# A graph layer's edge loop: row-fetched tiles in every fourth chunk instead of every seventh, TensorE's program written out, one half chunk left out

## The chip, the cores and the metric

The kernel runs on one core of a Trainium2 chip. The metric is the device time of one execution in microseconds. The engines are TensorE (PE), VectorE (DVE), ScalarE (ACT), GpSimd (POOL) and SyncE (SP); SP, ACT and POOL also issue DMAs, and POOL's are indirect ones (gathers).

## What is computed

One message-passing layer over N = 6250 nodes with 128 features and E = 200000 edges sorted by destination, with 64 features an edge, all in float32:

```python
h = relu(layernorm(x))
msg_in   = concat([h[src], h[dst], e])                    # 128 + 128 + 64
messages = silu(msg_in @ w1 + b1) @ w2 + b2
messages = messages * sigmoid(msg_in @ wg + bg)
agg = segment_sum(messages, dst) / max(degree, 1)
out = x + silu(concat([h, agg]) @ wu + bu)
```

## The kernel before

**Tables first.** The products of h with the node parts of w1 and wg are made once for each node: src_table and dst_table in DRAM, 256 wide (w1 part and gate part side by side). Nodes go in 49 tiles of 128 and 13 quads of tiles. PE makes the products, ACT (source) or DVE (destination) moves them to staging buffers, a ring of four, and SP stores them (store_tables, L206). own_to_rows makes h @ wu + bu ("own rows") of nine quads before the edge loop; the tenth to thirteenth go into free z banks at the end of it. DVE splits the biases into bf16 parts for the bias products, checks that each chunk's destinations lie in a window of 64 nodes, and writes a flag (flag_i) that every engine reads before it takes the branch `windowed`.

**The edge loop.** Edges go in 196 chunks of 1024 (8 tiles of 128), each in two halves of four tiles. The last chunk repeats 704 edges of the one before; these are masked out, so its first half holds only repeated ones, but is still computed. Of each half:

- PE, z_products (L956): lhs (64 rows of edge features over 64 rows that mark the node of the window) times rhs (edge weights over 64 rows of dst_table), into PSUM zp.
- DVE, z_add (L833): adds the gathered src_table rows (gath). ACT, sigmoids (L769). DVE, a_mul (L846): the silu. PE, transposes (L945). ACT, transposed (L762): copies the transposed activations. PE, bias and w2_products (L426, L965). DVE, gate (L855). PE, add_messages (L978, L982): sums of messages into the window, in PSUM sum_p; once a chunk DVE adds that to the node sums (add_window, L866).
- Once a chunk: DVE hot_rows (L808) and hot_cols (L815) make the marks of the two one-hot matrices, counts (L822) the degrees.

**What sets the order.** Every engine's program is an order written by hand, with semaphore waits. PE's order in its loop is z_products(s), transposes(s - 1), add_messages(s - 2), w2_products(s - 1); it is a run-time loop (Fori) over pairs of chunks, all other engines' programs are written out. zp, mp, sig and msg have two buffers, one for each half; lhs and rhs two, one for each chunk; gath has four (RING).

**Who fetches the source rows.** POOL issues one indirect gather for each tile of 128 edges (gathers, L721, L718), and may run up to four chunks ahead of z_add. In every seventh chunk (SPAN) the last tile is not gathered: its 128 rows of 1 KB are fetched by one plain DMA each (fetch_rows, L643), 64 from SP's queue and 64 from ACT's, spread over the seven chunks before. For each row the queue computes an address from a register and issues (L657); after each 16 rows it loads 16 indices into registers (L654). ACT puts its rows between sigmoids(s) and the next transposed copy.

**SP's order, once a chunk** (load, L676): wait until z_products of the chunk two before are done, issue the loads of destination rows (L665) and edge features (L667), load the window's base from base_i into a register (L670), issue the load of 64 rows of dst_table (L673), then its share of the fetched rows.

**After the loop,** update_* computes the shares, silu and output, quad by quad; POOL adds x (L626) and SP stores.

## Time and profile before

| | us |
|---|---|
| median of 3 runs | 2028.58 (2026.45 to 2029.75) |
| the profiled execution's own time | 2029.59 |
| its span in the profile | 2027.8 |
| busy PE / DVE / POOL / ACT | 1830.0 / 1517.2 / 1472.6 / 668.1 |

The profile is of one execution. The page gives busy time by engine, the chain of work that ended last with its shares of the span, and groups of instructions; "issue" is time in which an engine waited for nothing that the profile shows. Issuing DMAs and register work are not counted as busy, so SP has no busy time at all there: its queue is seen only in the timeline (marked SPq, as ACTq for ACT's) and in its own waits.

### The profile page before, as it was taken

Reading aid. Unit: us, or ns where it says so; the run is one execution under the profiler, and the core shown is the slowest. Engines: PE = TensorE matmul, PEld = TensorE weight load, DVE = VectorE, ACT = ScalarE, POOL = GpSimd, SP = SyncE. Lnnn points to the kernel's source line nnn. Section 1 sums busy time; section 2 is a strip of 40 time slices with the busy share of each in tenths; the row PEclk is TensorE's granted clock in tenths of the full one; section 3 lists DMA queues with packets and bytes.
Section 4 is the critical chain, followed back from the end, with each engine's and each line's share of the span. In section 5 each row is a group of like instructions: output and inputs, shape, how many; then the busy total and the mean of one; then the engine's idle time right before and its main releaser. Section 6 shows DMA issues by size and latency. Waiting matters only on the chain.

```text
span 2027.8 us, 46968 instructions
## 1 busy us (share of the span) xinstructions
PE 1830.0 (90%) x12291; PEld 1651.0 (81%) x12291; DVE 1517.2 (75%) x2418; ACT 668.1 (33%) x846; POOL 1472.6 (73%) x1562
## 2 busy tenths in 40 slices
PE   7699999999989998888999999899898889898897
PEld 6589998888888888777888888788787888788787
DVE  6578887777777777777787777777777777777775
ACT  5233333333333333333333333333333333333333
POOL 0767777777777777777777777777777777777773
PEclk8899999999999999999999999999999999999999
DMA  8767777666666666666666666666667666666662
GB/s 266 228 155 178 176 177 170 166 165 166 169 172 168 161 170 166 171 168 167 169 165 167 167 170 170 167 165 167 168 162 171 173 164 167 164 169 170 168 163 80
DMA packets 155409, 343.88 MB, mean 170 GB/s; under 512 B 38598, under 2 KB 80644, under 8 KB 155236
## 3 DMA queue, kind: packets, MB, share of 16 engines
q0 software_dynamic: 73680, 201.29, 39.4%
q1 hardware_dynamic: 74532, 137.44, 26.0%
q10 hardware_dynamic: 7024, 3.68, 0.8%
q14 instruction: 166, 1.36, 0.2%
q8 instruction: 7, 0.11, 0.0%
HBM read 326.25 MB, written 16.00 MB: 169 GB/s over the span
## 4 chain that ended last, share of the span: by engine, by line
POOL 49%; PE 19%; issue 17%; DMA 8%; DVE 5%; ACTq 1%; ACT 0%; POOLq 0%; DVEq 0%
POOL gath L718 48%; DMA gath<-src_table,idx 8%; PE zp L956 6%; PE mp L965 3%; PE sum_p L978 3%; DVE zp L833 2%; PE mp L945 2%; PE zp L432 1%; PE mp L426 1%; DVE lhs L808 1%; DVE acts L846 1%; POOL gath L626 1%; PE sum_p L982 0%; PE mp L481 0%; ACTq L195 0%
## 5 line engine op out<-in xcount | busy, mean ns | idle before, releaser
L718 POOL DMA_INDIRECT gath<-src_table,idx x1535 | 1454.8, 948 | 523.2 <-issue 447.1
L956 PE MATMUL zp<-rhs,lhs 128*128 128x256 f32 x3136 | 756.5, 385 | 3.5 <-issue 3.5
L833 DVE TENSOR_TENSOR zp<-zp,gath 128x1024 f32<-128x1024 f32 x392 | 474.5, 1211 | 259.8 <-DMA gath<-src_table,idx 205.4
L956 PEld LDWEIGHTS zp<-rhs,lhs 128*128 128x128 f32 x3136 | 578.7, 195 | 68.4 <-issue 3.6
L762 ACT COPY aT<-mp 128x512 f32<-128x512 f32 x392 | 229.4, 585 | 1044.4 <-PE mp L945 1023.0
L769 ACT ACTIVATE sig<-zp 128x1024 f32<-128x1024 f32 x392 | 401.9, 1025 | 236.6 <-DVE zp L833 232.1
L965 PEld LDWEIGHTS mp<-w_square,aT 128*128 128x128 f32 x3136 | 433.1, 200 | 11.4
L965 PE MATMUL mp<-w_square,aT 128*128 128x128 f32 x3136 | 431.7, 283 | 0.0
L978 PE MATMUL sum_p<-hot,msgs 128*128 128x64 f32 x3136 | 400.2, 271 | 0.0
L945 PE MATMUL mp<-ident,acts 128*128 128x128 f32 x1568 | 247.4, 281 | 157.7 <-DVE acts L846 157.5
L978 PEld LDWEIGHTS sum_p<-hot,msgs 128*128 128x128 f32 x3136 | 387.9, 195 | 0.0
L945 PEld LDWEIGHTS mp<-ident,acts 128*128 128x128 f32 x1568 | 179.7, 141 | 245.8 <-DVE acts L846 221.0
L855 DVE TENSOR_TENSOR msgs<-mp,sig 128x512 f32<-128x512 f32 x392 | 271.1, 692 | 83.0 <-PE mp L965 73.8
L846 DVE TENSOR_TENSOR acts<-zp,sig 128x512 f32<-128x512 f32 x392 | 266.5, 680 | 1.1 <-ACT sig L769 1.1
L808 DVE TENSOR_SCALAR_CACHE_REDUCE lhs<-lhs,own_node 64x1024 f32<-64x1024 uint16 x196 | 250.6, 1278 | 8.0 <-issue 1.7
L815 DVE TENSOR_TENSOR hot<-fixed,drel 128x512 f32<-128x512 f32 x196 | 135.6, 692 | 114.4 <-PE sum_p L982 111.3
L426 PE MATMUL mp<-b_parts,ones_bf 128*128 128x512 bf16 x401 | 159.6, 398 | 12.7 <-DVE b_parts L419 6.3
L982 PE MATMUL sum_p<-count,ones 128*128 128x64 f32 x392 | 79.5, 286 | 0.0
L982 PEld LDWEIGHTS sum_p<-count,ones 128*128 128x128 f32 x392 | 63.0, 202 | 0.0
L426 PEld LDWEIGHTS mp<-b_parts,ones_bf 128*128 128x128 bf16 x401 | 49.7, 124 | 15.8 <-ACT aT L762 8.0
L866 DVE TENSOR_TENSOR sums<-sums,sum_p 128x128 f32 x196 | 54.5, 278 | 1.9 <-PE sum_p L982 1.9
L432 PE MATMUL zp<-w_node,hT 128*128 128x256 f32 x196 | 46.8, 391 | 3.1 <-DVE msgs L391 0.8
(91 smaller groups left out, 336.3 us busy)
## 6 DMA issues: line engine op xcount, KB each, us to landing
lhs<-in_dst_rows SPq DMA_DIRECT2D x196, 256.0 KB
lhs<-in_e_ch SPq DMA_DIRECT2D x196, 256.0 KB
direct<-src_table SPq DMA_DIRECT2D x1792, 1.0 KB
direct<-src_table ACTq DMA_DIRECT2D x1792, 1.0 KB
gath<-src_table,idx POOLq DMA_INDIRECT x1535
rhs<-dst_table SPq DMA_DIRECT2D x196, 64.0 KB
src_table<-gath SPq DMA_DIRECT2D x12, 512.0 KB, 3.3
dst_table<-sig SPq DMA_DIRECT2D x6, 512.0 KB, 4.6
```

Of the source, the lines that this page charges most:

```text
L426: nc.tensor.matmul(to, ones_bf[:, :], b_parts[:, which, 0:width // D, :].rearrange("p t d -> p (t d)"), start=True, stop=True, skip_group_ ...
L718: return pool.indirect_dma_start(out=to, out_offset=None, in_=table[:, :], in_offset=bass.IndirectOffsetOnAxis(ap=index, axis=0))
L762: nc.scalar.copy(act_T[s % 2][:, :], mp[s % 2][:, :]).then_inc(aT_done, 1)
L769: nc.scalar.activation(sig[s % 2][:, :, :].rearrange("p t c -> p (t c)"), zp[s % 2][:, :], ACT.Sigmoid).then_inc(sig_done, 1)
L808: nc.vector.tensor_scalar(lhs[k][WINDOW:P, :], dst_row[k].bitcast(u16)[:, 0::2], own_node[WINDOW:P, c:c + 1], None, ALU.is_equal, ALU.add, ...
L833: last = nc.vector.tensor_tensor(z[:, 0:tiles, :], z[:, 0:tiles, :], gath[c % RING][:, b * HALF:b * HALF + tiles, :], ALU.add)
L846: nc.vector.tensor_tensor(act_in[b], zp[b][:, :].rearrange("p (t c) -> p t c", t=HALF)[:, :, 0:D], sig[b][:, :, 0:D], ALU.mult).then_inc(a ...
L855: nc.vector.tensor_tensor(msg[b], mp[b][:, :].rearrange("p (t c) -> p t c", t=HALF), sig[b][:, :, D:2 * D], ALU.mult).then_inc(msg_done, 1)
L945: last = nc.tensor.transpose(mp[b][:, t * P:(t + 1) * P], act_in[b][:, t, :], ident[:, :])
L956: last = nc.tensor.matmul(zp[b][:, t * 2 * D:(t + 1) * 2 * D], lhs[k][:, e0:e0 + P], rhs[k][:, :], start=(t % 2 == 0), stop=True, skip_gro ...
L965: last = nc.tensor.matmul(mp[b][:, t * D:(t + 1) * D], act_T[b][:, t * P:(t + 1) * P], w2_sb, start=False, stop=True, skip_group_check=True)
L978: last = nc.tensor.matmul(sp_[:, 0:WINDOW], msg[b][:, t, :], hot[k][:, b * HALF + t, :], start=(b == 0 and t == 0), stop=True, skip_group_ ...
```

## The change

- SPAN goes from 7 to 4: 49 tiles are fetched by row, not 28. SP issues 16 rows a chunk, ACT 8 a half chunk. The first 128 rows are fetched ahead of the edge loop: SP's 64 in eights, one lot behind each of the first eight stores of dst_table, ACT's 64 in one piece ahead of its own-row copies. The index array is laid out in rows of 64, and there are eight semaphores for landed rows, not four.
- Window bases are loaded into registers 16 at a time, on SP and on DVE, not one by one.
- PE's loop is written out: transposes(p), add_messages(p - 1), w2_products(p), z_products(p + 2). DVE does a_mul(p) ahead of gate(p - 1).
- The last chunk's first half (repeated edges alone) is left out, and the one repeated tile of its second half: 391 halves (HALVES).
- Own rows: seven quads before the edge loop, six inside it, after halves 80, 88, ... 120; none after it.
- The bias split, the window check and the masking come ahead of the staging of dst_table; the flag is written after its fifth quad. ACT loads the tables of Sqrt and Sigmoid early through two one-column activations, the first ahead of its first DMAs. The first quad's source products are not put off by one quad.

```diff
-PAIRS = CHUNKS // 2
-SPAN = 7
+HALVES = 2 * CHUNKS - 1
+SPAN = 4
...
-OWN_EARLY = QUADS - 5
-OWN_FILL = QUADS - 4
+OWN_EARLY = 7
+OWN_LATE = {80 + 8 * k: OWN_EARLY + k for k in range(QUADS - OWN_EARLY)}
+BASES = 16
...
+def half_of(p):
+    return (p // 2, p % 2) if p < HALVES - 1 else (CHUNKS - 1, 1)
+def halves_through(c):
+    return min(2 * c + 2, HALVES)
+def half_tiles(p):
+    c, h = half_of(p)
     first = REPEATED // P if c == CHUNKS - 1 else 0
-    end = TILES - 1 if c % SPAN == SPAN - 1 else TILES
-    return [t for t in range(h * HALF, (h + 1) * HALF) if first <= t < end]
-def rows_gathered(c, h):
-    return 16 * sum(len(gathered_tiles(k, h)) for k in range(c % RING, c + 1, RING))
+    return [t for t in range(h * HALF, (h + 1) * HALF) if first <= t]
+def fetched_by_row(p):
+    c, h = half_of(p)
+    return h == 1 and c % SPAN == SPAN - 1
+def gathered_tiles(p):
+    return half_tiles(p)[:-1] if fetched_by_row(p) else half_tiles(p)
...
+                    if table is dst_table and q < 8:
+                        if q == 0:
+                            all_stored(sp, src_stored)
+                            sp.wait_ge(direct_idx_in, 16)
+                        fetch_rows(sp, mybir.EngineType.SP, 0, 0, range(8 * q, 8 * q + 8), row_nodes)
...
-                if q >= 1:
+                if q == 0:
+                    src_rows(0)
+                elif q >= 2:
                     src_rows(q - 1)
...
+            all_stored(act, src_stored)
+            act.wait_ge(direct_idx_in, 16)
+            fetch_rows(act, mybir.EngineType.Activation, ENGINE_ROWS, 0, range(ENGINE_ROWS), row_nodes)
+            nc.scalar.activation(warm[:, :], ones[:, 0:1], ACT.Sigmoid)
+            for q in range(OWN_EARLY):
+                own_rows(act, q, q % 2)
+        def own_rows(act, q, bank):
+            w = len(quad_tiles(q)) * D
+            act.wait_ge(own_up, q + 1)
+            nc.scalar.copy(own[:, QUAD * q:QUAD * q + w // D, :].rearrange("p t d -> p (t d)"), mp[bank][:, 0:w]) \
+                .then_inc(own_done, 1)
...
+            split_biases(dve)
+            relative(dve)
+            check_windows(dve)
+            mark_repeated(dve)
...
+                if q == FLAG_AT:
+                    dve.wait_ge(outside_sum, 1)
+                    nc.vector.tensor_copy(flag_i[:, :], sp_[0:1, 0:1]).then_inc(flag_done, 1)
...
+            if rows.start == 0 and j >= 2:
                 eng.wait_ge(z_sum, 2 * direct_chunk(j - 2) + 2)
-            for r in direct_share(step, steps):
-                r += row0
+            for r in range(row0 + rows.start, row0 + rows.stop):
                 if r % 16 == 0:
                     _, nodes[:] = nc.values_load_multi_w_load_instructions(
-                        direct_idx[4 * j + r // 32:4 * j + r // 32 + 1, r % 32:r % 32 + 16], engines=(kind,), min_val=0,
+                        direct_idx[2 * j + r // 64:2 * j + r // 64 + 1, r % 64:r % 64 + 16], engines=(kind,), min_val=0,
                         max_val=N - 1, skip_runtime_bounds_check_because="indices of rows of x")
                 eng.dma_start(direct[j % 2][r:r + 1, :], src_table[ds(nodes[r % 16], 1), :]) \
-                    .then_inc(direct_in[j % 4], 16)
+                    .then_inc(direct_in[j % 8], 16)
...
+        def window_bases(c, kind):
+            return list(nc.values_load_multi_w_load_instructions(
+                base_i[0:1, c:min(c + BASES, CHUNKS)], engines=(kind,), min_val=0, max_val=LAST_BASE,
+                skip_runtime_bounds_check_because="clipped where they are made")[1])
...
-                        load_window(window_base(c), c % 2)
-                    bases_ = [window_base(k) for k in range(2)]
-                    all_stored(sp, dst_stored)
-                    for k in range(2):
-                        load_window(bases_[k], k)
-                    sp.wait_ge(direct_idx_in, 16)
-                    nodes = []
+                        load_window(bases_[c % BASES], c % 2)
                     for c in range(CHUNKS):
-                        if c >= 2:
-                            load(c)
-                        for step in range(0 if c == 0 else c + 1, c + 2):
-                            fetch_rows(sp, mybir.EngineType.SP, 0, step, SPAN, nodes)
+                        if c % BASES == 0:
+                            bases_ = window_bases(c, mybir.EngineType.SP)
+                        if c == 0:
+                            all_stored(sp, dst_stored)
+                        if c < 2:
+                            load_window(bases_[c], c)
+                            continue
+                        load(c)
+                        j, step = (c + 2) // SPAN, (c + 2) % SPAN
+                        if j < DIRECTS:
+                            fetch_rows(sp, mybir.EngineType.SP, 0, j, direct_share(step, SPAN), nodes)
...
-                    for s in range(2 * CHUNKS):
-                        if s > 0:
-                            transposed(s - 1)
-                        sigmoids(s)
-                        if s == 0:
-                            own_rows(act, OWN_EARLY, OWN_FILL)
-                        for step in range(0 if s == 0 else s + 2, s + 3):
-                            fetch_rows(act, mybir.EngineType.Activation, ENGINE_ROWS, step, 2 * SPAN, nodes)
-                    transposed(2 * CHUNKS - 1)
...
+                    for p in range(HALVES):
+                        if p > 0:
+                            transposed(p - 1)
+                        if p - 1 in OWN_LATE:
+                            own_rows(act, OWN_LATE[p - 1], p % 2)
+                        sigmoids(p)
+                        j, step = p // (2 * SPAN) + 1, p % (2 * SPAN)
+                        if j < DIRECTS:
+                            fetch_rows(act, mybir.EngineType.Activation, ENGINE_ROWS, j, direct_share(step, 2 * SPAN),
+                                       nodes)
+                    transposed(HALVES - 1)
...
+                act.wait_ge(made, 3)
+                nc.scalar.activation(warm[:, :], ones[:, 0:1], ACT.Sqrt)
...
-                    for c in range(CHUNKS):
-                        z_add(2 * c)
-                        if c + 1 < CHUNKS:
-                            hot_rows(c + 1)
-                        if c > 0:
-                            gate(2 * c - 1)
-                        a_mul(2 * c)
-                        if c > 0:
-                            base = window_base(c - 1)
-                        z_add(2 * c + 1)
-                        if c + 1 < CHUNKS:
-                            hot_cols(c + 1)
-                        if c > 0:
-                            add_window(c - 1, base)
-                        gate(2 * c)
-                        a_mul(2 * c + 1)
-                        if c + 1 < CHUNKS:
+                    for p in range(HALVES - 1):
+                        c, h = half_of(p)
+                        if c % BASES == 1 and h == 0:
+                            bases_ = window_bases(c - 1, mybir.EngineType.DVE)
+                        z_add(p)
+                        if h == 0:
+                            if c + 1 < CHUNKS:
+                                hot_rows(c + 1)
+                        else:
+                            if c + 1 < CHUNKS:
+                                hot_cols(c + 1)
+                            if c > 0:
+                                add_window(c - 1, bases_[(c - 1) % BASES])
+                        a_mul(p)
+                        if p > 0:
+                            gate(p - 1)
+                        if h == 1 and c + 1 < CHUNKS:
                             counts(c + 1)
-                    base = window_base(CHUNKS - 1)
-                    gate(2 * CHUNKS - 1)
-                    add_window(CHUNKS - 1, base)
+                    p = HALVES - 1
+                    z_add(p)
+                    a_mul(p)
+                    gate(p - 1)
+                    add_window(CHUNKS - 2, bases_[(CHUNKS - 2) % BASES])
+                    gate(p)
+                    add_window(CHUNKS - 1, bases_[(CHUNKS - 1) % BASES])
...
-                    def steps(i, first):
-                        for j in range(4):
-                            s, c = 4 * i + j, 2 * i + j // 2
-                            if not (first and j < 2):
-                                pe.wait_ge(a_done, s - 1)
-                            z_products(s, c, j, i + 1)
-                            if first and j == 1:
-                                own_to_rows(pe, OWN_EARLY, OWN_FILL)
-                                pe.wait_ge(own_done, OWN_FILL)
-                            if not (first and j == 0):
-                                if not (first and j <= 2):
-                                    pe.wait_ge(msg_done, s - 2)
-                                transposes(s - 1, (j - 1) % 4)
-                            if not (first and j < 2):
-                                add_messages(s - 2, c - 1, (j - 2) % 4, first)
-                            if not (first and j == 0):
-                                w2_products(s - 1, (j - 1) % 4)
-                    steps(0, True)
-                    with pe.Fori(1, PAIRS) as i:
-                        steps(i, False)
-                    s = 4 * PAIRS
-                    pe.wait_ge(a_done, s - 1)
-                    own_products(OWN_FILL)
-                    pe.wait_ge(msg_done, s - 2)
-                    transposes(s - 1, 3)
-                    add_messages(s - 2, CHUNKS - 1, 2, False)
-                    w2_products(s - 1, 3)
-                    own_products(OWN_FILL + 1)
-                    add_messages(s - 1, CHUNKS - 1, 3, False)
-                    pe.wait_ge(a_done, s)
-                    for q in range(OWN_FILL + 2, QUADS):
-                        own_products(q)
+                    z_products(0)
+                    z_products(1)
+                    pe.wait_ge(own_done, OWN_EARLY)
+                    for p in range(HALVES):
+                        transposes(p)
+                        if p > 0:
+                            add_messages(p - 1)
+                        w2_products(p)
+                        if p + 2 < HALVES:
+                            z_products(p + 2)
+                        if p in OWN_LATE:
+                            own_products(OWN_LATE[p], 1 - p % 2)
+                    add_messages(HALVES - 1)
```

## Rows read from the trace of the kernel before

**Rows 1.** The page: busy time of each engine, and the chain that ended last.
```profile
PE 1830.0 (90%) x12291; PEld 1651.0 (81%) x12291; DVE 1517.2 (75%) x2418; ACT 668.1 (33%) x846; POOL 1472.6 (73%) x1562
...
POOL 49%; PE 19%; issue 17%; DMA 8%; DVE 5%; ACTq 1%; ACT 0%; POOLq 0%; DVEq 0%
```
**Rows 2.** Groups of instructions: count, busy us, mean ns, idle before and who ended it.
```profile
L718 POOL DMA_INDIRECT gath<-src_table,idx x1535 | 1454.8, 948 | 523.2 <-issue 447.1 <-DMA src_table<-gath 48.9 <-DVE zp L833 24.4
```
**Rows 3.** Waits, 400 to 1900 us: who waited for whom, us, times, longest.
```profile
POOL gath L718 <- DVE zp L833: 13.7, 45, 0.3
```
**Rows 4.** Timeline, all engines, 1000 to 1032 us (start, length): the first and last of 27 gathers.
```profile
999.28 0.94 POOL L718 DMA_INDIRECT gath<-src_table,idx  x1 [0.30 <-issue]
...
1031.81 0.95 POOL L718 DMA_INDIRECT gath<-src_table,idx  x1 [0.31 <-issue]
```
**Rows 5.** Waits of SP's own queue, 120 to 1960 us.
```profile
SPq L665 <- PE zp L956: 408.9, 188, 7.6
```
**Rows 6.** Line L665 alone, 120 to 1960 us: ns min/median/max.
```profile
L665 SPq DMA_DIRECT2D lhs<-in_dst_rows x190: 476/485/486, 121.4 to 1952.0; - x190
```
**Rows 7.** Timeline of SP: one chunk's issues without and one with an index load.
```profile
1006.68 0.60 SPq L667 DMA_DIRECT2D lhs<-in_e_ch  x1
1008.48 0.50 SPq L673 DMA_DIRECT2D rhs<-dst_table  x1
1010.24 3.53 SPq L657 DMA_DIRECT2D direct<-src_table  x9
1020.41 0.49 SPq L665 DMA_DIRECT2D lhs<-in_dst_rows  x1
...
1023.42 5.03 SPq L657 DMA_DIRECT2D direct<-src_table  x9
1028.93 0.49 SPq L665 DMA_DIRECT2D lhs<-in_dst_rows  x1
```
**Rows 8.** Timeline of ACT and its queue, 1021 to 1030 us.
```profile
1021.68 1.02 ACT L769 ACTIVATE sig<-zp 128x1024 f32<-128x1024 f32 x1 [0.19 <-DVE zp L833]
1021.82 1.78 ACTq L657 DMA_DIRECT2D direct<-src_table  x5
1025.25 0.58 ACT L762 COPY aT<-mp 128x512 f32<-128x512 f32 x1 [2.54 <-PE mp L945]
1026.08 1.02 ACT L769 ACTIVATE sig<-zp 128x1024 f32<-128x1024 f32 x1 [0.24 <-DVE zp L833]
1027.47 1.63 ACTq L657 DMA_DIRECT2D direct<-src_table  x4
```
**Rows 9.** Timeline around the first chunks.
```profile
71.53 0.57 SPq L216 DMA_DIRECT2D dst_table<-sig  x1
86.23 1.05 PE L481 MATMUL mp<-w_square,hT 128*128 128x128 f32 x8
90.76 5.11 PE L956 MATMUL zp<-rhs,lhs 128*128 128x256 f32 x16 [3.48 <-issue]
95.91 0.50 SPq L665 DMA_DIRECT2D lhs<-in_dst_rows  x1
110.72 0.95 POOL L718 DMA_INDIRECT gath<-src_table,idx  x1 [4.78 <-DVE zp L833]
112.79 0.49 SPq L665 DMA_DIRECT2D lhs<-in_dst_rows  x1
```
**Rows 10.** The page's DMA issues: KB each, median us from issue to landing.
```profile
src_table<-gath SPq DMA_DIRECT2D x12, 512.0 KB, 3.3
dst_table<-msgs SPq DMA_DIRECT2D x3, 512.0 KB, 6.1
```
**Rows 11.** Timeline of the end: last gather, chunk 194's load, last z products.
```profile
1960.51 0.49 SPq L665 DMA_DIRECT2D lhs<-in_dst_rows  x1
...
1980.43 0.95 POOL L718 DMA_INDIRECT gath<-src_table,idx  x1 [0.30 <-issue]
1989.28 1.89 PE L956 MATMUL zp<-rhs,lhs 128*128 128x256 f32 x8
```

284 lines of the change are left out of this document (133 added, 151 removed).

## The prediction

> **What bounds the kernel now.** I read the page first, then the groups, the waits and the timelines. The page shows PE busy for 90% of the span, but the chain that ended last lies for 49% on POOL and for 17% in "issue" [rows 1]. The groups name what POOL does: 1535 gathers of 948 ns, each after about 0.30 us in which it waits for nothing the profile shows [rows 2]. From 400 to 1900 us POOL waited for DVE 45 times, never over 0.3 us [rows 3], the normal gap, so the ring of four chunks never stops it there. From the first to the last of 27 gathers 32.53 us pass [rows 4]; over 26 steps that is 1.251 us a gather. A chunk has 7.857 of them now (8, less one every seventh), so 9.83 us. PE is no bound: SP's chunk loads, which wait for the z products, come 8.52 us apart when PE catches up (1020.41 and 1028.93 [rows 7]).
>
> The reader should then look at a queue that is in no busy figure. SP issues each chunk's three loads and 64 of every 128 directly fetched rows. Its own waits add up to 408.9 us in 1840 us [rows 5], with 190 chunk loads in the same stretch [rows 6]. So SP works (1840 - 408.9) / 190 = 7.53 us a chunk and is free for only 2.2 us.
>
> **POOL's part.** With every fourth chunk, 49 tiles are fetched by row instead of 28, so 1514 gathers are left: 21 x 1.251 = 26.3 us less, and 7.75 x 1.251 = 9.70 us a chunk.
>
> **SP's part, the term that decides.** Rows a chunk on SP go from 64/7 = 9.14 to 16, index loads from 0.57 to 1. Nine rows took 3.53 us [rows 7]; with 0.23 us for the last issue that is 3.30 / 8 = 0.413 us a row, register work and issue. An index load inside a run of nine adds 5.03 - 3.53 = 1.50 us [rows 7]. What goes is the base load of each chunk: between the end of L667 (1007.28) and L673 (1008.48) lie 1.20 us [rows 7]; address work stays, about 0.19 us by my estimate from the 0.18 us that a row needs beside its 0.23 us issue, so 1.01 us go. One load of 16 bases in 16 chunks adds 1.5 / 16 = 0.09 us.
> From the whole: 7.53 + 6.86 x 0.413 + 0.43 x 1.50 - 1.01 + 0.09 = 10.09 us. From the pieces: 0.49 + 0.05 (L665), 0.60 (L667), 0.19, 0.50 (L673), 0.18 to the first row, 1.50 for the index load, 15 x 0.413 + 0.23 for 16 rows, 0.09, and 0.10 for the wait's own dispatch: 10.12 us, less 0.2 where the index load is a fast one, so 9.9. Lower bound: the pieces with a load that adds only 1.1 us, 9.7; upper: 10.3, as ACT's rows collide more. I take 10.0, between the two, since the first holds collisions and small waits that need not grow with the rows.
> That is over POOL's 9.70 and over today's 9.83. Nothing hides it: SP takes its instructions in order, behind the 16 rows stands the next chunk's load (L665, L667, L673), and behind that hot_rows on DVE and the z products on PE. POOL then idles on its ring.
>
> **ACT's part.** Its rows go from 4.6 to 8 a half chunk, between sigmoid and the next transposed copy. Five rows end 1.92 us after the sigmoid's start, the copy starts after 3.57 us [rows 8]. At (1.78 - 0.23) / 4 = 0.39 us a row, eight end after 3.1 us, hidden. With an index load, every second half, four rows end at 3.02 us [rows 8], eight at 4.6: 1.0 us late (bounds 0 and 2 us). PE's 8.52 us a chunk becomes 9.5 us: no bound alone, but no cover either.
>
> **The start.** After the first dst store SP now issues eight rows behind each of eight stores: from about 51 us (POOL, which waits for the same tables, starts at 52.3) 64 x 0.413 + 4 x 1.50 = 32 us and eight stores of 0.45 us, to 87 us. The staging ring of four then holds back the last store from 71.5 us [rows 9] to about 92. With 0.6 us of issue, 6.1 us to its landing, 1.0 us for two window loads and 3.3 us for theirs [rows 7, 9, 10] the first z products start at 103 instead of 90.8 us. Bounds of this delay: 0 and 20 us; I take 12. Flag, bias split and window check, done earlier, fill DVE's and PE's idle time and gain nothing once the store is late; alone they are worth at most the 3.48 us before the z products [rows 9] and the 2 to 4 us of own rows. ACT's 64 rows (about 30 us) end near 82 us, ahead of the own rows' need. The early table loads move about 1.3 us of ACT by less than that in either direction.
> Chunk 2 was loaded at 95.9, chunk 3 at 112.8 us [rows 9]; now 108 and, without the row burst that held ACT, 120 us.
>
> **Edits with nothing on the path.** PE's order was already transposes(p), sums(p - 1), w2(p), z(p + 2); written out it stays. DVE's a_mul ahead of gate lets PE start its transposes some 0.7 us sooner, in slack; bounds 0 and 0.7 us a half. Own rows of six quads in the loop cost PE 6 x 1.4 us (1.05 of products [rows 9], the rest bias), covered by PE's 0.5 to 1.5 us a chunk of idle time; uncovered, 8 us.
>
> **The end.** Before, the last z products start at 1989.28 us, 38.5 us ahead of the end [rows 11]. No own rows behind the last sums and one tile fewer in the last half save 2.5 us: 36. Load of chunk 194 to its z products: 1.9 us of issue and some 3.8 to landing, 5.7; two more halves of 4.26 us (8.52 / 2): 50 us from that load to the end. The left-out half (one period, 4.2 us) is in this.
>
> **Sum.** Chunk 3's load 120, 191 periods of 10.0 = 1910, tail 50: span 2080 us. The profiled execution took 2029.59 us on a span of 2027.8, so 1.8 us lie around it, and the shown median 2028.58 is 1.0 us under it: 2081.
>
> **A page against it.** The rows price a row's issue at 0.41 us of SP. The Trainium skill, page "DMA: Bandwidth & Descriptors", section "Issuing engines are not separate DMA queues", says that starting DMAs from several engines saves only the sequencer's time, which is "usually small relative to the DMA itself". By that, SP's part would be nothing and rival one would come about. For 1 KB transfers the trace disagrees: 16 of them fill two thirds of a chunk.
>
> **Rivals.**
> One, POOL stays the bound (the other side). If a chunk costs SP under 9.70 us, the saved gathers count. Place: L718. POOL's third release by the ring, at 110.7 us [rows 9], comes at about 118 (first z products at 103 and their add, then eight gathers); 1514 - 31 - 8 = 1475 gathers follow: 118 + 1845.7 = 1963.7. From the last gather's end (1981.4 [rows 11]) to the end are 46.4 us, less 2.5 and the left-out half, 4.2: 40. Span 2004, faster by 1.2%. For it: 2.2 us of SP idle time now, the bases loaded by sixteens. Against: both sums above.
> Two, ACT and PE set the pace. Where the late copy costs 1.4 to 1.8 us a chunk rather than 1.0 (more collisions, and PE at its lower clock after waits), a chunk takes 9.9 to 10.3 us: 193 x 10.1 from 120 us and 36 behind it make about 2105. For it: PE at 8.52 us has only 1.5 us under the forecast pace, and both late copies and late loads take from that. Against: half of the halves have cover.
> Three, SP at its lower bound: 9.75 us a chunk gives 120 + 1862 + 50 = 2032, no change to the eye.
>
> **Chances.** SP sets the pace at 9.85 to 10.2 us: 0.60 (2053 to 2120, likeliest 2081). ACT and PE: 0.13. POOL: 0.19. Three: 0.08. About 0.2% (4 us) is what a measurement of this kernel tells from no change. Faster is rival one and a bit of three, 0.20; same 0.05; slower 0.75. The range reaches down to rival one and up to rival two's middle: 2002 to 2112. The likeliest case's own is 2053 to 2115.
>
> **What would show it.** SP's waits for z products (408.9 us now) fall to near nothing and L665 starts 10.0 us apart; POOL's waits for DVE's z_add grow from 24 us to some 70, far over 0.3 us each; the chain leaves POOL for SP's issues, loads and PE; the first z products start near 103 us. Wrong if SP still waits over 1 us a chunk, if POOL's gathers stay 1.251 us apart without gaps, or if the copies on ACT start right behind the rows while SP waits.

## The result and the profile after

The changed kernel takes 2138.32 us (median of 4 runs, 2131.91 to 2145.63) against 2028.89 us for the kernel before: a ratio of 1.0543, 95% interval 1.0506 to 1.0579. The forecast was 2081 us, with a range to 2112. So the direction and the mechanism held, and the size was twice what was forecast: 109 us more instead of 52.

The page of the changed kernel, engine times and the chain that ended last by engine (shares of the span), answers to [rows 1]:

```profile
span 2134.5 us, 53091 instructions
PE 1827.6 (86%) x12058; PEld 1663.2 (78%) x12255; DVE 1514.8 (71%) x2436; ACT 665.9 (31%) x846; POOL 1449.5 (68%) x1541
...
SPq 44%; issue 17%; PE 16%; DVE 6%; ACTq 6%; DMA 6%; ACT 4%; POOL 1%; DVEq 0%; POOLq 0%
```

POOL did 23 us less work than before, as planned, and its share of the chain fell from 49% to 1%. The largest share now belongs to SPq, the queue that issues loads. It is not in the line of busy times at all: whoever reads only that line sees every engine less busy and a kernel that is 5% longer.

The waits of SP's own queue in the changed kernel, 120 to 1960 us (who waited for whom: us in total, times, longest), answer to [rows 5]:

```profile
SPq L691 <- PE zp L980: 19.0, 9, 4.1
SPq L674 <- DVE zp L864: 16.8, 20, 1.4
```

408.9 us of waiting for z products became 19.0 in the same 1840 us, so SP issues nearly all the time. (The second line, for the index load L674, turns out below to be no wait that held the queue.) The other engines wait for SP. Waits of the changed kernel from 400 to 1900 us, [rows 3] before:

```profile
DVE lhs L839 <- DMA lhs<-in_dst_rows: 136.8, 87, 4.3
...
POOL gath L743 <- DVE zp L864: 87.5, 89, 4.2
```

DVE's hot_rows(c) waits for the load that SP issues late, and POOL, through the ring of gather buffers, for DVE's z_add. Before, POOL's 45 waits for z_add never went over 0.3 us; now they go to 4.2.

The timeline of SP in the changed kernel shows two chunks one after the other (start, length; L677 are the 16 row DMAs), as [rows 7] did:

```profile
999.94 0.48 SPq L691 DMA_DIRECT2D lhs<-in_dst_rows  x1
1000.47 0.59 SPq L693 DMA_DIRECT2D lhs<-in_e_ch  x1
1001.24 0.54 SPq L696 DMA_DIRECT2D rhs<-dst_table  x1
1003.42 6.75 SPq L677 DMA_DIRECT2D direct<-src_table  x16
1010.23 0.48 SPq L691 DMA_DIRECT2D lhs<-in_dst_rows  x1
...
1011.60 0.51 SPq L696 DMA_DIRECT2D rhs<-dst_table  x1
1013.76 6.40 SPq L677 DMA_DIRECT2D direct<-src_table  x16
1020.21 0.48 SPq L691 DMA_DIRECT2D lhs<-in_dst_rows  x1
...
1021.51 0.49 SPq L696 DMA_DIRECT2D rhs<-dst_table  x1
1023.65 6.74 SPq L677 DMA_DIRECT2D direct<-src_table  x16
1030.44 0.48 SPq L691 DMA_DIRECT2D lhs<-in_dst_rows  x1
```

The loads L691 start 10.29, 9.98 and 10.23 us apart, and the next L691 follows 0.05 us behind the last row: no wait in between. The 1.64 and 1.65 us ahead of each group of 16 are the index load L674 (median 1.43 us, below) with the address work of the first row. The third chunk is one of the 20 in which L674 is listed as waiting for DVE's z_add (1.2 us here), and yet 1.65 us lie between the end of its L696 and its first row, as in the others. Over the whole loop the 22 chunks with such an entry take 10.11 us on average, and the 147 with no wait at all and no load of window bases 10.06. So the 16.8 us are not counted as waiting here. Every sixteenth chunk is longer, by the load of 16 window bases: here 11.17 us.

```profile
245.58 0.48 SPq L691 DMA_DIRECT2D lhs<-in_dst_rows  x1
...
249.03 6.39 SPq L677 DMA_DIRECT2D direct<-src_table  x16
256.75 0.48 SPq L691 DMA_DIRECT2D lhs<-in_dst_rows  x1
```

The start of the changed kernel, [rows 9] before:

```profile
52.74 34.49 ACTq L677 DMA_DIRECT2D direct<-src_table  x64
71.14 1.22 DVE L418 TENSOR_TENSOR msgs<-zp,b_all 128x1024 f32<-128x1024 f32 x1 [5.26 <-DMA dst_table<-msgs]
96.36 0.87 SPq L239 DMA_DIRECT2D dst_table<-sig  x1
105.51 2.07 PE L980 MATMUL zp<-rhs,lhs 128*128 128x256 f32 x4 [8.83 <-DMA rhs<-dst_table]
124.81 0.48 SPq L691 DMA_DIRECT2D lhs<-in_dst_rows  x1
```

The last dst store is at 96.36 instead of 71.53 us, because DVE's staging tiles wait for stores that stand behind rows on SP; the first z products start at 105.51 instead of 90.76, and chunk 3's load at 124.81 instead of 112.79.

And the end, [rows 11] before (L604 is the update behind the loop):

```profile
2076.71 0.48 SPq L691 DMA_DIRECT2D lhs<-in_dst_rows  x1
...
2093.72 1.46 PE L980 MATMUL zp<-rhs,lhs 128*128 128x256 f32 x6
...
2103.61 3.65 PE L604 MATMUL mp<-w_square,sums 128*128 128x128 f32 x16
```

From chunk 3's load to chunk 194's lie 1951.9 us in 191 chunks: 10.22 us a chunk, where the kernel before took (1960.51 - 112.79) / 191 = 1847.7 / 191 = 9.67. Of the 106.7 us between the two spans, 1951.9 - 1847.7 = 104 came from the pace and 12 from the start, and some 9.5 went back at the end, where the repeated half is gone.

### The profile page after: what moved, and what is told of

The parts are those of the page before. It is cut to its first block, busy times and chain, and to the rows that moved or that the text cites. A ratio compares the mean times of both kernels' runs of the same rounds, so it can differ in the third digit from the quotient of the medians.

```text
span 2134.5 us, 53091 instructions
## 1 busy us (share of the span) xinstructions
PE 1827.6 (86%) x12058; PEld 1663.2 (78%) x12255; DVE 1514.8 (71%) x2436; ACT 665.9 (31%) x846; POOL 1449.5 (68%) x1541
## 3 DMA queue, kind: packets, MB, share of 16 engines
q1 hardware_dynamic: 77204, 138.83, 25.1%
q8 instruction: 100, 1.64, 0.3%
## 4 chain that ended last, share of the span: by engine, by line
SPq 44%; issue 17%; PE 16%; DVE 6%; ACTq 6%; DMA 6%; ACT 4%; POOL 1%; DVEq 0%; POOLq 0%
SPq L677 28%; SPq L674 8%; PE zp L980 7%; ACTq L677 5%; DMA lhs<-in_dst_rows 5%; PE mp L1001 4%; DVE zp L864 4%; SPq L693 3%; SPq L696 3%; ACT sig L797 2%; SPq L691 2%; PE sum_p L1013 2%; ACT aT L789 1%; PE mp L993 1%; DVE acts L877 1%
## 5 line engine op out<-in xcount | busy, mean ns | idle before, releaser
L743 POOL DMA_INDIRECT gath<-src_table,idx x1514 | 1431.7, 946 | 632.3 <-issue 445.2
L864 DVE TENSOR_TENSOR zp<-zp,gath 128x1024 f32<-128x1024 f32 (+1 forms) x391 | 467.5, 1196 | 152.4 <-PE zp L980 151.3
L797 ACT ACTIVATE sig<-zp 128x1024 f32<-128x1024 f32 x391 | 401.0, 1026 | 78.9 <-DVE zp L864 71.2
L1013 PE MATMUL sum_p<-hot,msgs 128*128 128x64 f32 x3126 | 410.2, 275 | 0.7 <-DVE msgs L887 0.7
L993 PEld LDWEIGHTS mp<-ident,acts 128*128 128x128 f32 x1563 | 188.0, 142 | 179.6 <-DVE acts L877 148.6
L887 DVE TENSOR_TENSOR msgs<-mp,sig 128x512 f32<-128x512 f32 x391 | 266.3, 681 | 9.6 <-PE mp L1001 9.6
L846 DVE TENSOR_TENSOR hot<-fixed,drel 128x512 f32<-128x512 f32 x196 | 135.6, 692 | 58.7 <-PE sum_p L1017 57.8
L446 PEld LDWEIGHTS mp<-b_parts,ones_bf 128*128 128x128 bf16 x404 | 42.9, 106 | 132.2 <-ACT aT L789 129.3
L446 PE MATMUL mp<-b_parts,ones_bf 128*128 128x512 bf16 x207 | 81.2, 392 | 0.2 <-ACT aT L789 0.2
L452 PE MATMUL zp<-w_node,hT 128*128 128x256 f32 x196 | 53.2, 423 | 16.9 <-DVE sig L418 7.9
L452 PEld LDWEIGHTS zp<-w_node,hT 128*128 128x128 f32 x196 | 39.4, 210 | 26.9 <-DVE sig L418 9.9
```

The costliest lines, as they stand in the source:

```text
L743: return pool.indirect_dma_start(out=to, out_offset=None, in_=table[:, :], in_offset=bass.IndirectOffsetOnAxis(ap=index, axis=0))
L797: nc.scalar.activation(flat(sig[p % 2])[:, 0:w], zp[p % 2][:, 0:w], ACT.Sigmoid) \
L864: last = nc.vector.tensor_tensor(z[:, 0:n, :], z[:, 0:n, :], gath[c % RING][:, tiles[0]:tiles[0] + n, :], ALU.add)
L887: nc.vector.tensor_tensor(msg[b][:, 0:n, :], mp[b][:, :].rearrange("p (t c) -> p t c", t=HALF)[:, 0:n, :], sig[b][:, 0:n, D:2 * D], ALU.mu ...
L993: last = nc.tensor.transpose(mp[b][:, i * P:(i + 1) * P], act_in[b][:, i, :], ident[:, :])
L1013: last = nc.tensor.matmul(sp_[:, 0:WINDOW], msg[b][:, i, :], hot[c % 2][:, t, :], start=(p % 2 == 0 and i == 0), stop=True, skip_group_che ...
```

## The experiments

Theory A was that SP's own instructions set the pace: 16 rows, an index load and three loads a chunk. The rivals were that ACT's queue does, with its 8 rows a half, or that the waits at the collisions of both do. A third (Theory C) was that many small transfers slow the DMA engines themselves, whoever issues them. A direct tile is one that is fetched by row. The brackets behind each time are its ratio to the kernel before, which was measured again beside each group of kernels (2028 to 2031 us), and the 95% interval of that ratio; differences between groups are good to about 2 us.

**Half the DMAs on SP, on ACT, on both.** Two rows of the direct tile are fetched with one DMA. (The odd rows then hold their neighbour's data, and DVE waits for that many fewer landings.)

```diff
+                if j > 0 and kind in PAIRED:
+                    if r % 2 == 0:
+                        eng.dma_start(direct[j % 2][r:r + 2, :],
+                                      src_table[ds(nodes[r % 16], 1), :].to_broadcast([2, 2 * D])) \
+                            .then_inc(direct_in[j % 8], 16)
+                    continue
...
+        PAIRED = (mybir.EngineType.SP,)
```

> The changed kernel, but SP fetches each even row with one DMA that writes it to two partitions, so that it issues 32 row DMAs for each fetched tile instead of 64, with the same bytes; the odd rows of SP's half get their neighbour's data (this part of the computation is changed). The first tile's rows stay as they are. Theory A (SP's queue, 10.22 us a chunk between its chunk loads, is the bound): SP falls to about 6.9 us of work a chunk, so the pace goes to the next bound, POOL's 9.70 us or ACT's late copies (9.5 to 9.9): 2030 to 2075 us, SP waits over 2 us a chunk for z products again. Theory B (ACT's rows ahead of the transposed copy set the pace): stays at 2120 to 2140 us. Theory C (the DMA engines are slowed by many small transfers): the bytes are the same, 2120 to 2140 us.

> The same halving for ACT's row DMAs alone (odd rows of ACT's half get their neighbour's data). Theory A (SP's queue is the bound): the period stays at SP's own work, 10.0 to 10.2 us; only the some 36 us in which SP waited for late z products can go: 2100 to 2138 us. Theory B (ACT sets the pace): 2030 to 2050 us. Theory C: 2120 to 2140 us.

> Both halvings at once. Theory A, and B alike: no queue is the bound any more, POOL's 7.75 gathers a chunk at 1.251 us set 9.70 us; with the late start of the changed kernel (the ring's third release near 122 us), 1475 gathers and 40 us behind them: 2005 to 2015 us. Theory C (small transfers slow the DMA engines, whoever issues them, by bytes): over 2100 us.

Measured: SP halved 2092.23 us (1.0308, 1.0273 to 1.0344), ACT halved 2124.35 (1.0467, 1.0436 to 1.0497), both halved 2012.24 (0.9904, 0.9874 to 0.9935). The chains by engine, first of SP halved:

```profile
PE 32%; ACTq 27%; ACT 15%; DVE 13%; issue 10%; SPq 1%; DMA 1%; POOL 1%; POOLq 0%; DVEq 0%
```

Of ACT halved:

```profile
SPq 47%; PE 21%; issue 16%; DMA 9%; DVE 4%; ACT 1%; POOL 1%; ACTq 0%; DVEq 0%; POOLq 0%
```

Of both halved:

```profile
POOL 43%; PE 22%; issue 16%; DMA 8%; DVE 7%; SPq 2%; ACTq 1%; ACT 1%; POOLq 0%; DVEq 0%
```

Three kernels, three different bounds. With SP relieved its waits for z products come back to 564.0 us, and the kernel is still 3% slower than before, above the 2030 to 2075 us that were expected: it runs into the ring of ACT's queue, PE and DVE. With ACT relieved 14 us are won and SP stays the bound. Only with both relieved does POOL set the end, and then the 21 gathers saved are worth what they should be. Theory C is out: the pages list the same 77204 packets and 138.83 MB on the queue of SP's and ACT's DMAs in the changed kernel and in all three halved ones, so the DMA engines had the same to move, and only the number of issues fell. So two queues are over POOL's pace, one behind the other. The forecast had only the first over it ("no bound alone", at 9.5 us a chunk).

How far over is the second? ACT's timeline in the kernel with SP halved, one chunk (L800 is the copy of the transposed half, L808 the sigmoid, L683 the rows):

```profile
1000.82 1.02 ACT L808 ACTIVATE sig<-zp 128x1024 f32<-128x1024 f32 x1 [0.24 <-DVE zp L875]
1002.19 3.34 ACTq L683 DMA_DIRECT2D direct<-src_table  x8
1005.63 0.58 ACT L800 COPY aT<-mp 128x512 f32<-128x512 f32 x1 [3.79 <-DVE zp L875]
...
1009.75 0.58 ACT L800 COPY aT<-mp 128x512 f32<-128x512 f32 x1 [2.61 <-PE mp L1004]
1010.58 1.02 ACT L808 ACTIVATE sig<-zp 128x1024 f32<-128x1024 f32 x1 [0.25 <-DVE zp L875]
```

Sigmoid to sigmoid it is 9.76 us. In the half with an index load the copy starts 4.81 us after the sigmoid, right behind the last row; in the other half it starts when PE's transposes are done. Against the 3.57 us of [rows 8] that is 1.24 us late, and 8.52 + 1.24 = 9.76. The forecast had 1.0 and 9.5. With 9.76 us in all 191 chunks, and its own start (chunk 3's load at 123.6 us) and end (60.1), this kernel would take 2050 us; it took 2092, and most of the rest is below.

**The kernel before with every fourth chunk.** Nothing but the spacing of the direct tiles is taken from the change.

```diff
-SPAN = 7
+SPAN = 4
-        direct_idx = sb("direct_idx", [P, 32], i32)
+        direct_idx = sb("direct_idx", [P, 64], i32)
```

> The kernel before with SPAN = 4 alone (index array in rows of 64 so that it fits). Theory AB: SP's work is 7.53 + 6.86 x 0.42 + 0.43 x 1.4 + 0.06 for the instructions fetched in addition = 11.1 us a chunk, 0.9 more than in the changed kernel, since the base is loaded once a chunk. 113 + 191 x 11.1 + 60 = 2293 us, within 2260 to 2320. If instead ACT's queue alone set the pace (9.75 us measured with SP relieved), it would be 2050 us or less; if the edits beside the rows made the changed kernel slow, under 2138 us.

Measured: 2256.44 us (1.1107, 1.1074 to 1.1139), SP's waits for z products 11.0 us in 18 times. The spacing alone costs some 226 us, and the rest of the change gives 118 back. What was expected was 2293, 37 more, in a range from 2260 on. Its timeline has the reason (L667 the second load, L673 the window load, both with a load from memory to registers ahead of them, as the rows have):

```profile
1005.44 0.64 SPq L667 DMA_DIRECT2D lhs<-in_e_ch  x1
1007.29 0.50 SPq L673 DMA_DIRECT2D rhs<-dst_table  x1
1008.99 6.75 SPq L657 DMA_DIRECT2D direct<-src_table  x16
```

Between the window load and the first row are 1.20 us, where the changed kernel needs 1.64. The index load's own rows (ns min/median/max) say it too, first of this kernel:

```profile
L654 SPq TENSOR_LOAD <-direct_idx x196: 974/1026/1476, 81.1 to 2189.1; - x196
```

Then of the kernel after the change:

```profile
L674 SPq TENSOR_LOAD <-direct_idx x196: 983/1433/2512, 50.6 to 2068.7; - x196
```

Behind a base load that ended 1 us before, the median index load is 0.4 us shorter; the mean is 0.26 shorter (1.16 against 1.42 us), as it is so in 124 of 192 chunks. So the sixteenfold base load does not win the 1.01 us of the forecast: in a chunk such as this one it takes away 1.21 - 0.18 = 1.03 us and gives 0.44 back.

**Every seventh chunk, with all else of the change.**

```diff
-SPAN = 4
+SPAN = 7
...
-                        j, step = (c + 2) // SPAN, (c + 2) % SPAN
+                        j, step = (c + SPAN - 2) // SPAN, (c + SPAN - 2) % SPAN
```

The second edit fits SP's rows to the new spacing: with (c + 2), SP would issue some rows of the first tile a second time.

> The changed kernel with SPAN = 7 instead of 4 (SP's start of the second tile's rows moved to fit) and nothing else changed. Theory AB (SP's queue at 10.2 us a chunk and ACT's at 9.75, each over POOL's pace): both fall under POOL's 9.83 us, which then sets the pace. The start stays late (third ring release near 122 us), 1495 gathers are left then, and 40 us follow: 2033 us, within 2025 to 2045. If the other parts of the change (DVE's order, PE written out, own rows in the loop) cost something of their own on the path: 2050 us or more.

Measured: 2034.32 us (1.0023, 1.0012 to 1.0035), as expected; SP waits 599.2 us in the stretch where the kernel before had 408.9, and the chain lies for 43% on POOL. The other parts of the change, all together, neither win nor lose while POOL sets the pace. Of the 109 us, 104 hang on the fourth chunk.

**Fewer rows for SP, more for ACT.** SP fetches 48 rows of each direct tile, ACT 80.

```diff
-ENGINE_ROWS = P // 2
+ENGINE_ROWS = 48
```

> The changed kernel with 48 of each tile's 128 rows fetched by SP and 80 by ACT, instead of 64 and 64. Theory A alone (SP's queue is the bound, ACT has room): SP falls by 4 rows and a quarter of an index load to 8.2 us, 2010 to 2045 us. Theory AB: ACT has ten rows in each half, its copies come 0.7 us later without and with an index load, and five of eight halves have a load instead of four: 9.75 + 1.4 + 0.2 = 11.3 us a chunk, 122 + 192 x 11.3 + 45 = 2335 us, within 2250 to 2360.

Measured: 2363.72 us (1.1635, 1.1582 to 1.1687). That is 4 us over the expected range (2250 to 2360). The chain by engine:

```profile
ACTq 46%; PE 24%; issue 13%; DVE 8%; ACT 7%; POOL 0%; POOLq 0%; DVEq 0%
```

Moving rows from one queue to the other only changes which of them is late. From chunk 3's load (134.5 us) to chunk 194's (2303.5) a chunk takes 11.36 us on average; the six with own rows, which the next experiments are about, take 18 to 22 us each, and the other 185 take 11.06. That is 1.3 us over the 9.76 of above, near the 1.6 that four rows more at 0.4 us would be.

**ACT's copy of the own rows.** The changed kernel has a gap on ACT at six chunks (L363 is the copy of the own rows, L797 the sigmoid):

```profile
609.69 0.59 ACT L363 COPY hT<-mp 128x512 f32<-128x512 f32 x1 [4.21 <-PE mp L507]
...
610.18 1.03 ACT L797 ACTIVATE sig<-zp 128x1024 f32<-128x1024 f32 x1
...
613.01 0.59 ACT L789 COPY aT<-mp 128x512 f32<-128x512 f32 x1 [1.81 <-PE mp L993]
```

I read that the copy, which waits 4.21 us for PE's own products, holds the sigmoid behind it, and set it behind the sigmoid, first in the changed kernel, then in the one with SP halved.

```diff
-                        if p - 1 in OWN_LATE:
-                            own_rows(act, OWN_LATE[p - 1], p % 2)
                         sigmoids(p)
+                        if p - 1 in OWN_LATE:
+                            own_rows(act, OWN_LATE[p - 1], p % 2)
```

> The changed kernel with one swap on ACT: in the loop the own-row copy comes behind the sigmoid of the same half, not ahead of it. In the changed kernel that copy waits for PE's own products, which stand behind z_products(p + 2), and the sigmoid waits behind it: about 4.7 us, six times. Theory: SP is the bound there and hides half of it, so the six long chunks (14 us over the median together) go: 2138 - 14 = 2124 us, within 2115 to 2132. If SP hides all of it: 2136 to 2138.

> The half-work SyncE kernel (two of its rows with one DMA, the odd rows hold a neighbour's data), and ScalarE's copy of the own rows set behind the sigmoids of the same chunk instead of ahead of them. Theory A: with SyncE relieved, ScalarE's queue sets the pace at 9.75 us a chunk and each of the six own-row chunks adds some 5 us, because the copy waits for the own products that stand behind z_products of two chunks on; behind the sigmoids the copy waits with nothing queued up that is late: 2092 - 6 x 4.7 = 2064 us (2058 to 2072), mean period 9.8. Theory B: the six long chunks come from TensorE's own products themselves or from what the copy takes away, wherever it stands: 2088 to 2094 us.

Measured: 2134.85 us (1.0508, 1.0478 to 1.0539) and 2087.59 (1.0289, 1.0270 to 1.0308). Both moved by 3 to 5 us, where 14 and 28 were expected, and in the second kernel the six chunks were still 13.6 to 15.6 us long. The reading was wrong, or half of it. ACT in the second kernel:

```profile
509.47 1.03 ACT L808 ACTIVATE sig<-zp 128x1024 f32<-128x1024 f32 x1
513.78 0.58 ACT L363 COPY hT<-mp 128x512 f32<-128x512 f32 x1 [3.28 <-PE mp L507]
513.92 3.25 ACTq L683 DMA_DIRECT2D direct<-src_table  x8
517.26 0.58 ACT L800 COPY aT<-mp 128x512 f32<-128x512 f32 x1 [2.90 <-issue]
```

The sigmoid is on time now, but the copy still waits 3.28 us, and the eight row DMAs, which stood in ACT's idle time in every other half, stand behind it; the copy of the transposed half waits for them. The stall moved from one follower to the next. The Trainium skill, page "PSUM — Partial Sum Buffer", section "Engine vs sequencer instructions", calls ScalarE's queue strictly first in, first out; these four rows agree, also for the DMAs that it issues: the first of the eight starts at 513.92, once the copy that waited has started.

So two more kernels, both with SP halved: the copy behind the row DMAs, and no own rows in the loop at all.

```diff
                             fetch_rows(act, mybir.EngineType.Activation, ENGINE_ROWS, j, direct_share(step, 2 * SPAN),
                                        nodes)
+                        if p - 1 in OWN_LATE:
+                            own_rows(act, OWN_LATE[p - 1], p % 2)
```

> The half-work SyncE kernel, ScalarE's copy of the own rows behind the sigmoids and also behind ScalarE's row fetches of that half. Theory A: with the copy behind the sigmoids alone (2088 us) the stall stayed, because ScalarE waited 3.3 us in the copy for TensorE's own products and only then issued 3.3 us of fetches, with the transposed copy behind them; with the fetches ahead of the copy they fill that wait, and each of the six falls by some 2 us: 2088 - 12 = 2076 us (2070 to 2080). Theory B: the fetches lie elsewhere on the path and nothing is won: 2086 to 2090 us.

```diff
-OWN_EARLY = 7
+OWN_EARLY = QUADS
```

> The half-work SyncE kernel (the odd rows of SyncE's pairs hold a neighbour's data) with all 13 quads of own rows ahead of the loop and none in it. Theory A: the six chunks of 13.7 to 15.8 us instead of 9.75 come from the own rows in the loop, whatever the order of ScalarE's copy and sigmoid; the six at the start end at about 104 us, before the first z products at 105.5, and cost nothing: 2092 - 33 = 2059 us (2054 to 2064), mean period 9.8. Theory B: the long chunks have another cause at the same places: 2085 us or more.

Measured: 2073.81 us (1.0228, 1.0211 to 1.0245) and 2064.32 (1.0175, 1.0158 to 1.0192). The first came as expected, the second 0.3 us over the end of its range (2054 to 2064). Of ACT in the first of them:

```profile
512.88 1.03 ACT L808 ACTIVATE sig<-zp 128x1024 f32<-128x1024 f32 x1
513.04 2.85 ACTq L683 DMA_DIRECT2D direct<-src_table  x7
517.20 0.59 ACT L363 COPY hT<-mp 128x512 f32<-128x512 f32 x1 [3.28 <-PE mp L507]
518.59 0.59 ACT L800 COPY aT<-mp 128x512 f32<-128x512 f32 x1 [0.81 <-PE mp L1004]
```

Sigmoid to transposed copy is 5.7 us instead of 7.8. The six own rows in the loop cost 28 us where ACT sets the pace (2092 to 2064), half of it for ACT's row DMAs behind the wait. At the start they cost about 1 us (first z products at 105.9 us, 104.6 with six of them in the loop), since the first z products wait for memory there anyway.

The same in the changed kernel:

> The kernel after the change, with all 13 quads of own rows ahead of the loop. Theory A: SyncE's queue covers most of the six stalls, of which its periods show 4.1, 2.7, 1.2 and 3.6 us at chunks 50, 54, 58 and 62 and under 1 us at the two others: 2138 - 12 = 2126 us (2121 to 2131). Theory B: SyncE covers them all and the long periods there have another cause: 2135 to 2139 us. If the own rows carried the whole miss, it would fall to 2085 us.

Measured: 2126.77 us (1.0483, 1.0466 to 1.0501): 11.6 us less, as read from its periods. SP's pace covers the rest of the 28.

**The start.** Every seventh chunk, and the rows of the first direct tile fetched behind the first window loads, as in the kernel before; then also the copy behind the sigmoid.

```diff
-                        if c < 2:
-                            load_window(bases_[c], c)
-                            continue
-                        load(c)
...
+                            load_window(bases_[0], 0)
+                            load_window(bases_[1], 1)
+                            all_stored(sp, src_stored)
+                            sp.wait_ge(direct_idx_in, 16)
...
+                        for step in range(0 if c == 0 else c + 1, c + 2):
```

> Every seventh chunk instead of every fourth, and the rows of the first such tile not fetched between the destination table's stores, but behind the first window loads, as in the kernel before. Theory A: the fetches ahead of the stores cost the start some 12 us (first z products at 105.5 us after the change); with GpSimd setting the pace (as with every seventh chunk, 2034 us) the time falls one for one with the start, less what the late tile costs: 2020 us (2014 to 2027), first z products near 85 to 90 us. Theory B: the start is set by the index loads or by GpSimd's own order: 2031 to 2036 us.

> The last one with ScalarE's copy of the own rows behind the sigmoids. Theory A: where GpSimd sets the pace, a stall of ScalarE of 4.7 us is largely made good by gathers that run ahead: 0 to 4 us below the last one. Theory B: each of the six stalls goes through to GpSimd's next gather: 20 to 28 us below the last one, 1990 to 2000 us.

Measured: 2019.22 us (0.9942, 0.9925 to 0.9958) and 2017.14 (0.9940, 0.9923 to 0.9956). Of the first, the last dst store, the window loads and the first z products:

```profile
72.85 0.28 SPq L239 DMA_DIRECT2D dst_table<-sig  x1
...
83.61 1.60 SPq L688 DMA_DIRECT2D rhs<-dst_table  x2
```

```profile
86.15 6.62 PE L977 MATMUL zp<-rhs,lhs 128*128 128x256 f32 x16 [7.62 <-DMA rhs<-dst_table]
```

The last store is 23.5 us earlier than in the changed kernel and the z products 19.4 (with every seventh chunk and the early rows they start at 105.51 too); of that 15 us reach the end, as the burst of 27 rows then holds chunk 2's load (98.91 us). Rows between stores are thus no filling of idle time. The swap of ACT's copy gave 2 us here, within the 0 to 4 expected.

**A version with neither queue over POOL's pace.** Three direct tiles in 14 chunks, at places 4, 9 and 13: SP has 13.7 rows a chunk, ACT 6.9 a half. The late first rows stay. Once with the copy behind the sigmoid, once with all own rows ahead of the loop.

```diff
-SPAN = 7
-DIRECTS = CHUNKS // SPAN
+SPAN = 14
+PLACES = (4, 9, 13)
+DIRECTS = len(PLACES) * CHUNKS // SPAN
...
-    return SPAN * j + SPAN - 1
+    return SPAN * (j // len(PLACES)) + PLACES[j % len(PLACES)]
```

> Three row-fetched tiles in every 14 chunks (places 4, 9 and 13) with the late first rows and the copy behind the sigmoids: some 14 gathers fewer than with every seventh chunk, about 13.7 rows a chunk for SyncE (16 after the change) and 6.9 for ScalarE a chunk's half (8 after the change). Theory A: SyncE's 16-row chunk of 10.2 us falls by 2.3 rows of 0.41 us to 9.3 us, ScalarE's 9.75 to about 9.2, both under GpSimd's 9.74: 14 x 1.25 = 17 us below the last one, 1998 to 2008 us. Theory B: two queues so close to the pace of the third no longer make good each other's delays: 2015 us or more.

> Three row-fetched tiles in 14 chunks, late first rows, all own rows ahead of the loop. The six chunks of 11.8 to 15.7 us (2007 us kernel, mean period otherwise about 9.75) become regular: 24 us less, and the own rows' copies end at about 85.4 us, beside the first z products at 85.6: 1984 us (1978 to 1992). If the stalls are made good later by a queue with slack: 1995 to 2005 us.

Measured: 2007.48 us (0.9884, 0.9868 to 0.9901) and 2002.43 (0.9875, 0.9859 to 0.9892); the second is 1.3% faster than the kernel before and 6.4% than the changed one. SP waits for z products for 128.5 us in 120 to 1960 us; the chain:

```profile
POOL 39%; issue 16%; PE 15%; ACTq 9%; DVE 9%; DMA 8%; ACT 3%; POOLq 0%; DVEq 0%
```

POOL leads the chain, but ACT's queue is in it with 9% where it had 1% with every seventh chunk: the queues have little slack left. The expected 24 us for the own rows were 5. The likely reason, which no run shows apart: the stalls had been made good before, as POOL has four chunks of buffers to run ahead in and SP still waited 132.6 us in the version with them; the lengths of single chunks were added up as if nothing followed.

## Why the prediction was wrong, point by point

Its own ledger, in the span: 2134.5 measured, 2080 forecast.

| term | forecast | measured | us |
|---|---|---|---|
| chunk 3's load | 120 | 124.8 | +4.8 |
| SP's work a chunk, taken below both sums (10.09, 10.12) | 10.0 | 10.12 | +22 |
| SP's waits for z products a chunk | 0 | 0.10 | +20 |
| chunk 194's load to the end | 50 | 57.8 | +7.8 |

(10.12 is worked out as the prediction did for the kernel before: (1840 - 19.0) / 180, with 180 chunk loads in that stretch; the waits are the rest of the measured 10.22. In the version with the own rows ahead of the loop the waits are 7.1 us, the work (1840 - 7.1) / 181 = 10.13 and the pace 10.175, from 126.24 to 2069.72 us in 191 chunks. So own rows in the loop make up 9 of the 20 us.)

- **The bound moves from POOL to SP: right.** SP's waits, the chain and POOL's ring all moved as described, and so did the place of the new wait. Halving both queues' DMAs shows it: 2012 us, near the 2004 of rival one, which is what the kernel would have been with SP's and ACT's queues under 9.70.
- **The failed step is SP's term, "I took 10.0", and that 191 periods of it were added up with no wait.** Two sums from rows gave 10.09 and 10.12; 10.0 was picked below both, with the argument that the first holds collisions. Measured work is 10.12: 0.12 us look like nothing and were 22 us of 191 chunks. On top came waits of 0.10 us a chunk, 20 us, that the sum put at nothing ("fall to near nothing"); a queue that is the bound still stands now and then. The upper end of that term, 10.3, held the measured 10.22, but 2112 was given as the range's end, below the 2120 (in another sentence 2115) of its own likeliest case.
- **That the pieces gave 10.12 too is in part luck.** In the trace's own order of instructions SP pauses for about 0.34 us after every 128th of them, 81 times in the changed kernel: 28 us, or 0.14 a chunk. It is the difference between the groups of 6.75 and 6.40 us above; chunks with a pause take 10.25 us and those without 9.93 (70 and 99 chunks, leaving out waits and base loads). A chunk without a pause is thus 0.19 us below the sum of the pieces, and the pause, for which no piece stood, makes up most of that. (The sum from the whole holds 56 pauses of the kernel before.)
- **"Less 0.2 where the index load is a fast one": the wrong way round.** The base load of each chunk, taken away by the change, had been what made the index load behind it short (1026 ns median with it, 1433 without). The changed kernel's loads were not the fast ones.
- **ACT's part: mechanism right, size off.** 1.24 us late instead of 1.0, so 9.76 us a chunk instead of 9.5. It set no pace alone, but it stood 0.06 over POOL's 9.70, so that relieving SP alone could not have saved the change.
- **Own rows "covered": wrong.** PE's time was counted (8 us if uncovered), not what ACT's wait for it holds up: a sigmoid, or eight row DMAs and a copy. 11.6 us in the changed kernel, 28 where ACT sets the pace.
- **The start: mechanism right,** the last store at 96.4 instead of 92 and the z products at 105.5 instead of 103. Undone, with every seventh chunk, it wins 15 us. "The 2 to 4 us of own rows" and the 3.48 us of [rows 9] gave nothing, as said.
- **The end.** The last z products come 17.0 us after chunk 194's load (14.2 forecast) and 40.8 ahead of the end (36 forecast). The first 16 products of the update take 3.65 us; before, the same group had 2.05 us. They come behind a stretch of short waits, and PE's granted clock from 2095 us to the end is 0.82 of full, where it was 0.92 from 1990 us on in the kernel before. That the lower clock is what made them longer is not shown apart. The 2.5 us that were to be saved there were not.
- **The page weighed.** The Trainium skill, page "DMA: Bandwidth & Descriptors", section "Issuing engines are not separate DMA queues", calls the sequencer's time "usually small relative to the DMA itself". The runs here do not agree for 1 KB transfers from these two queues: 16 issues take 6.4 to 6.75 us of 10.2, and halving their number on both queues, at the same bytes, wins 126 us.
- **Rivals.** (In the first, 1475 x 1.251 is 1845.2, not 1845.7; it changes nothing.) One and three did not come, two had the right second bound and a time (2105) nearer to the result than the forecast, by its pace of 10.1 and not by its reason.

What stays open: the waits for z products that are left with the own rows ahead of the loop (7.1 us in the 1840), and what the pause of SP's queue is.

## What to carry to other kernels

A queue that only issues DMAs has no busy time in the profile; before work is moved to it, add up its instructions in one period from its timeline, register loads and address work included, and compare the sum with the period of the engine that is relieved. Do it for each queue that takes part: here two were over the bound, one hidden behind the other, and splitting the work otherwise only chose which. If two sums agree, take them, and do not round a term that is multiplied by 191; and leave something for the waits that even the bounding queue has.

When an in-order engine gets one more instruction that waits, price what is queued behind it, row DMAs too, and not the work that it waits for.

## What the runs showed of the hardware that was not expected

- A register load soon after another one is often shorter: 1026 ns median for 16 indices right behind a base load, 1302 in the kernel before, where rows stand between the two in part of the chunks, 1433 without. In the median, leaving the first out gave back 0.44 of its 1.03 us.
- The pause of about 0.34 us after each 128th instruction of SP's queue (81 in the changed kernel).
- The first 16 z products take 6.74 us where PE waited 7.47 us ahead of them. With all own rows ahead of the loop, and nothing else changed but those, PE waits for 0.81 us only, and they take 3.69. First with six of the own rows in the loop, then with none:

```profile
85.64 6.74 PE L984 MATMUL zp<-rhs,lhs 128*128 128x256 f32 x16 [7.47 <-DMA rhs<-dst_table]
```

```profile
84.11 3.69 PE L984 MATMUL zp<-rhs,lhs 128*128 128x256 f32 x16 [0.81 <-issue]
```

PE's granted clock over these products is 0.54 of full in the first, mostly the lower level of 1.2 GHz, and 1.00 in the second, the full 2.4 GHz. Work of no hurry, put into a wait ahead of work on the path, made the z products behind it 3 us shorter; how much of that reached the end is not shown.
